# Causal attention inside a routed transformer block: scores from bf16 parts fetched through memory, changed to fp32 scores on four row tiles, all on chip

## The chip, the cores and the metric

One Trainium2 chip, one program on its 8 cores (two dies of four). The metric is the device time of the slowest core in microseconds. A core has TensorE (PE; PEld is its weight loads), VectorE (DVE), ScalarE (ACT), GpSimd (POOL) and SyncE (SP, which here only issues DMAs). Matmul results land in PSUM, eight banks of 512 fp32 columns on 128 partitions.

## The reference

```python
x = L0_attn_x                                   # (4, 512, 128)
mod = (silu(L0_c) @ L0_wmod).reshape(4, 6, 1, -1)       # sa, ca, ga, sb, cb, gb
ga, gb = sign * maximum(abs, 0.25)
h = layernorm(x) * (1 + ca) + sa
# attention: 16 heads of 8, rope, causal, softmax over keys in fp32
q, k, v = heads(h @ Wq.T), heads(h @ Wk.T), heads(h @ Wv.T)
q, k = q * cos + rotate_half(q) * sin, k * cos + rotate_half(k) * sin
probs = softmax(where(causal, q @ k.T / sqrt(8), -max))
x = x + ga * ((probs @ v) @ Wo.T)
h = layernorm(x) * (1 + cb) + sb
# expert choice: 8 experts, each takes its 128 best tokens of 512 by softmax(h @ gate_w.T)
x = x + gb * sum_over_experts(gating * (silu(x_in @ w_gate.T) * (x_in @ w_up.T)) @ w_down.T)
```

## The kernel before

Two cores share one of the four sequences. Both do the whole attention (512 tokens are T = 4 tiles of 128; H = 16 heads of HD = 8), and each works out 64 of the 128 output columns of the experts. The program is written by hand, one instruction stream per engine with semaphores between them, so each engine's order is the order in the code.

**Start.** SP loads x, c, all of wmod, the attention weights, the rope table and small constants. DVE normalises x, TensorE turns it over, and two halves of h_t feed the fp32 projections of q, half-turned q, k, half-turned k and v. DVE and POOL apply rope.

**Splitting.** q and k (fp32) are each written as a sum of three bf16 parts. A head's 8 dimensions, times combinations of parts, fill 96 rows; three more rows hold the row maximum of the scores, itself in three bf16 parts, against keys of -1. One bf16 matmul with 99 live rows of 128 then gives scores with the maximum already subtracted. The rows of heads 0 to 3 are made on chip by 0/1 matmuls (select_queries, select_keys). For heads 4 to 15 the parts are stored to a scratch in DRAM (qk_scratch) and read back, replicated, by load_rows, 12 DMAs issued by SP.

**Attention.** Heads go in pairs p = 0..7. For each pair there are two passes over the causal scores. max_scores(p, k) puts queries on the partitions, adds MASKED above the diagonal with one bf16 matmul for each tile and head, and DVE takes the row maxima out of PSUM (take_maxima). POOL splits the maxima in three (split_maxima). For pairs 0 and 1 they are placed by matmuls and copied by ACT; for pairs 2 to 7 they are turned by TensorE, copied by DVE to mx_rows, and SP carries them by DMA into q_rows (semaphore m_in). exp_scores(p, chunk) then computes the scores again with keys on the partitions, ACT takes exp into probs_mem, POOL zeroes the half above the diagonal, and weigh multiplies by v (fp32, 32 columns for each head, so four heads stand side by side as four column tiles of the array) into OUT_BANK. The order between the streams is written out in MAX_AFTER, SPLIT_AFTER, TURN_AFTER, WEIGH_AFTER and OUTPUT_AFTER. SP's queue holds, in this order: the loads, the stores of the parts, load_rows for groups 1, 2 and 3, and then for each pair 2..7 the wait for its maxima, their DMA, and one expert's 640 KB weights.

**End of attention and experts.** After the last pair: weigh_last, turns, division by the sum, projection with wo_gated, residual, second layer norm, router logits and softmax (affinity). TensorE runs warm_up matmuls on the identity in the gaps. Then the experts: rank_tokens, count, gather, gate, up, down and scatter, which the change leaves as they are, apart from where some buffers lie.

Of the kernel before, what the change touches and what calls it, by code (L numbers as in the profile page):

```python
# [30 lines left out]
G, HG = 4, 4  # L31
PAIRS, HP = 8, 2
LEAD = 2
PARTS = 3
RUN = (PARTS + 1) * HD
ROWS = PARTS * RUN
ROWS_M = ROWS + PARTS
SELECTED = HG

MAX_BANKS = ((4, 5), (6, 7))  # L40
SELECT_BANKS = ((0, 1, 5, 6), (2, 3, 7, 4))
OUT_BANK = 6

WARM_UP = (9, 1, 3, 7, 6, 2, 1, 6)
VW = 32
HALVES = (slice(0, S // 2), slice(S // 2, S))
# [5 lines left out]
CAUSAL = sum(S - 128 * t for t in range(T))  # L52


# [4 lines left out]
EXP_CHUNKS = [(0, 0, 1), (0, 1, 1), (1, 0, 1), (1, 1, 1), (2, 0, 2), (3, 0, 2)]  # L59
EXPS = len(EXP_CHUNKS)  # L60

EXP_BANKS = [4, 5] * (EXPS // 2) * 5 + [4, 5, 0, 1, 2, 3] * 2 + [0, 1, 4, 5, 4, 5]

MAX_CHUNKS = [(3,), (2,), (1, 0)]

MAX_STREAM = [(p, k) for p in range(LEAD, PAIRS) for k in range(len(MAX_CHUNKS))]
MAX_AFTER = ((-1, 1, 2, 3, 4), (0, 1, 2, 4, 5), (1, 2, 4), (0, 1, 4), (0, 1))


PLACE_AFTER, COPY_AFTER = (0, 2), (0, 2)
SPLIT_AFTER = {(0, 1): 2, (0, 3): 3, (1, 3): 4, (2, 2): 5, (3, 2): 6, (4, 2): 7}
TURN_AFTER = {(1, 0): 2, (2, 0): 3, (2, 5): 4, (3, 5): 5, (4, 4): 6, (6, 0): 7}


WEIGH_AFTER = {(2, 0): [(0, 0, 0, 2)], (2, 2): [(0, 0, 2, 4)], (2, 4): [(0, 1, 1, 4)],
# [5 lines left out]
LATE_COPY = (5, 4)  # L83
OUTPUT_AFTER = {(5, 0): 0, (6, 2): 1, (7, 2): 2}


def constants():
# [5 lines left out]
    rope = np.stack([np.repeat(cos, H, 0), np.repeat(sin, H, 0)], 1).astype(np.float32)  # L93
    slot_of_column = np.tile(np.arange(SLOTS, dtype=np.float16), (128, 1))
    token = np.arange(128)[:, None] + 128 * np.arange(T)[None, :]
    return {"rope": rope, "slot_of_column": slot_of_column, "tokens_after": (S - 1 - token).astype(np.float32)}


def build(nc, x, c_t, wmod, attn_w, gate_t, expert_w, rope, slot_of_column, tokens_after, out):
    with ExitStack() as ctx:  # L100
# [6 lines left out]

        qk_scratch = nc.dram_tensor("qk_scratch", (2, PARTS + 1, D, S), BF16, kind="Internal").ap()

# [10 lines left out]
        def probs(p, t):  # L120

            first, width = HP * sum(S - 128 * i for i in range(t)), S - 128 * t
            return probs_mem[:, p % 4, first:first + HP * width].rearrange("p (h s) -> p h s", h=HP)


        x_sb = sb("x_sb", [128, T, D])
        c_sb = sb("c_sb", [128, 1])
        wmod_sb = sb("wmod_sb", [128, 6 * D])
        attn_sb = sb("attn_sb", [128, 6, D])
        gate_sb = sb("gate_sb", [128, E])  # L130
        slot_number = sb("slot_number", [128, SLOTS], F16)
        after = sb("after", [128, T])
# [3 lines left out]
        mask = sb("mask", [128, 128], BF16)  # L136
        later = sb("later", [128, S], BF16)
        ones_b = sb("ones_b", [128, 1], BF16)
        select_q = sb("select_q", [128, SELECTED, RUN], BF16)
        select_k = sb("select_k", [128, SELECTED, PARTS, ROWS], BF16)  # L140
# [8 lines left out]

        stats = sb("stats", [128, 2, T, 6])  # L150
        work = sb("work", [128, 2, 5, T])
        mean = sb("mean", [128, 2, T])
        var = sb("var", [128, 2, T])
        rstd = sb("rstd", [128, 2, T])
        xn = sb("xn", [128, 2, T, D])
# [126 lines left out]
        def _(sp):  # L282
# [46 lines left out]
            for e in range(PAIRS - LEAD, E):  # L329
                load_expert(e)  # L330
# [1102 lines left out]
```

## Time and profile before

| | |
|---|---|
| runs | 140.80, 141.89, 146.50 us; median 141.89 |
| profiled execution | span of the slowest core (core 3) 140.9 us; no time around it is recorded |
| spans of the cores | 134.2 to 140.9 us |
| busy share | PE 79%, PEld 52%, DVE 60%, ACT 45%, POOL 35% |
| mean granted TensorE clock, core 3 | 0.927 of 2.4 GHz |

A span runs from a core's first to its last instruction. The time is that of the slowest core, so it is read beside the span of core 3. A PE busy share says little by itself, since matmuls overlap; what ended each wait says more. A group of fp32 matmuls is counted twice, since TensorE runs each as two instructions with a weight load apiece (transposes as one).

### The profile page before, as it was taken

The numbers are of one execution on the slowest core, as the hardware profiler recorded it, in microseconds if no ns is written. First come the engines' busy times: TensorE is split into PE (matmuls) and PEld (weight loads), VectorE is DVE, ScalarE is ACT, GpSimd is POOL, SyncE is SP. The second block draws the span as 40 slices with busy tenths as digits, with TensorE's granted clock in tenths as the row PEclk, the third lists the DMA queues.
The fourth block names the chain that finished last, engine by engine and source line by source line (L and its number), as shares of the span: only waits on it lengthen the run. The fifth ranks groups of instructions, "written<-read, shape, count | busy, mean of one in ns | idle before, by whom it ended". The sixth has DMA issues, their size and how long they took to land.

```text
span 140.9 us, 3067 instructions; the slowest of 8 cores (134.2 to 140.9 us)
## 1 busy us (share of the span) xinstructions
PE 111.4 (79%) x1115; PEld 72.9 (52%) x1115; DVE 83.9 (60%) x267; ACT 63.4 (45%) x125; POOL 49.0 (35%) x146
## 2 busy tenths in 40 slices
PE   4779989940088660499999999858999999999982
PEld 1156533520035330155533456534797999999970
DVE  2854697970039591047843145867868887798531
ACT  3729276630037450136769674666342432342420
POOL 7850594123002751015566241276003113321330
PEclk9999999995559999569999999997799999999999
DMA  4740007122211171150555690000000000000001
GB/s 84 245 129 0 0 0 261 38 97 88 84 79 78 74 208 77 48 179 9 188 137 212 212 383 3 0 0 0 5 0 2 5 0 7 0 5 0 0 7 37
DMA packets 4318, 10.50 MB, mean 74 GB/s; under 512 B 1039, under 2 KB 2191, under 8 KB 4303
## 3 DMA queue, kind: packets, MB, share of 16 engines
q1 hardware_dynamic: 4303, 10.30, 22.4%
q8 instruction: 9, 0.15, 0.4%
q14 instruction: 6, 0.05, 0.1%
HBM read 9.21 MB, written 1.05 MB: 73 GB/s over the span
## 4 chain that ended last, share of the span: by engine, by line
PE 57%; DMA 24%; DVE 8%; ACT 4%; SPq 2%; issue 2%; POOL 1%; DVEq 0%; POOLq 0%; ACTq 0%
DMA k_rows<-qk_scratch 10%; DMA q_rows<-mx_rows 7%; PE bank L1022 6%; PE bank L753 6%; PE bank L787 6%; PE bank L1010 5%; DMA wmod_sb<-in_wmod 4%; PE bank L730 4%; PE bank L982 4%; PE bank L652 4%; ACT probs_mem L566 3%; PE bank L1036 2%; PE bank L681 2%; PE bank L1052 2%; DMA qk_scratch<-parts 2%; PE bank L802 2%
## 5 line engine op out<-in xcount | busy, mean ns | idle before, releaser
L566 ACT ACTIVATE probs_mem<-bank 128x512 f32<-128x512 f32 (+2 forms) x48 | 23.5, 528 | 28.4 <-PE bank L753 27.9
L1173 DVE TENSOR_REDUCE mx<-bank 128x2 f32<-128x1024 f32 (+3 forms) x32 | 24.9, 821 | 16.6 <-PE bank L732 16.6
L730 PE MATMUL bank<-k_rows,q_rows 128*128 128x256 bf16 (+2 forms) x64 | 16.6, 327 | 10.3 <-DMA k_rows<-qk_scratch 9.8
L445 POOL TENSOR_SCALAR_AFFINE_SELECT probs_mem<-probs_mem 128x256 f32<-128x256 f32 x32 | 12.9, 407 | 31.4 <-ACT probs_mem L566 31.0
L753 PE MATMUL bank<-q_rows,k_rows 128*128 128x512 bf16 (+3 forms) x64 | 15.9, 320 | 6.9 <-DMA q_rows<-mx_rows 6.3
L1319 DVE SCALAR_TENSOR_TENSOR rotated<-bank,affinity,later 128x512 bf16<-128x512 f32 (+3 forms) x32 | 15.7, 545 | 0.9 <-PE bank L943 0.9
L652 PE MATMUL bank<-ident_b 128*128 128x512 bf16 x37 | 13.3, 499 | 2.0 <-POOL ident L341 2.0
L730 PEld LDWEIGHTS bank<-k_rows,q_rows 128*128 128x128 bf16 x64 | 6.7, 104 | 14.9 <-DMA k_rows<-qk_scratch 10.3
L753 PEld LDWEIGHTS bank<-q_rows,k_rows 128*128 128x128 bf16 x64 | 5.3, 100 | 15.9 <-issue 7.4
L732 PE MATMUL bank<-mask,ident_b 128*128 128x128 bf16 x64 | 12.7, 231 | 0.0
L482 POOL CAST y_parts<-y 128x64 bf16<-128x64 f32 x7 | 1.7, 236 | 27.9 <-DVE y L1365 27.9
L626 ACT ACTIVATE x_exp<-bank,modulate 128x128 f32<-128x128 f32 x8 | 3.7, 458 | 15.6 <-PE bank L982 15.6
L787 PE MATMUL bank<-probs_mem,v_sb 128*32 128x256 f32 (+2 forms) x120 | 9.8, 406 | 0.2 <-POOL probs_mem L445 0.2
L1010 PE MATMUL bank<-x_exp,weights 128*128 128x128 f32 x64 | 9.2, 287 | 0.0
L1022 PE MATMUL bank<-x_exp,weights 128*128 128x128 f32 x64 | 9.1, 286 | 0.0
L1022 PEld LDWEIGHTS bank<-x_exp,weights 128*128 128x128 f32 x64 | 7.7, 191 | 1.4 <-issue 1.4
L1356 DVE TENSOR_TENSOR rest<-bank,qk 128x512 f32<-128x512 f32 (+1 forms) x9 | 5.6, 631 | 4.2 <-PE bank L1022 3.9
L643 ACT ACTIVATE qk<-bank 128x512 f32<-128x512 f32 (+1 forms) x9 | 4.9, 550 | 6.8 <-PE bank L1010 6.8
L1010 PEld LDWEIGHTS bank<-x_exp,weights 128*128 128x128 f32 x64 | 7.7, 191 | 0.5
L652 PEld LDWEIGHTS bank<-ident_b 128*128 128x128 bf16 x37 | 4.5, 127 | 6.3 <-issue 3.0
L732 PEld LDWEIGHTS bank<-mask,ident_b 128*128 128x128 bf16 x64 | 6.7, 105 | 1.5 <-issue 0.7
L982 PE MATMUL bank<-onehot,xn_parts 128*128 128x128 bf16 x96 | 6.7, 219 | 0.1
(187 smaller groups left out, 207.0 us busy)
## 6 DMA issues: line engine op xcount, KB each, us to landing
weights<-in_expert_w SPq DMA_DIRECT2D x8, 640.0 KB, 5.0
q_rows<-qk_scratch SPq DMA_DIRECT2D x9, 128.0 KB
k_rows<-qk_scratch SPq DMA_DIRECT2D x3, 384.0 KB
probs_mem<-in_rope SPq DMA_DIRECT2D x1, 512.0 KB, 7.3
qk_scratch<-parts SPq DMA_DIRECT2D x1, 512.0 KB, 4.1
wmod_sb<-in_wmod SPq DMA_DIRECT2D x1, 384.0 KB, 6.3
qk_scratch<-parts SPq DMA_DIRECT2D x1, 384.0 KB, 2.9
x_sb<-in_x SPq DMA_DIRECT2D x1, 256.0 KB, 2.8
```

Of the source, the lines that this page charges most:

```text
L445: pool.affine_select(out=w, in_=w, compare_op=ALU.is_ge, fill=0.0, base=0, pattern=[[0, HP], [1, 128]], channel_multiplier=-1).then_inc(pr ...
L566: act.activation(probs(p, t)[:, j:j + heads, :], bank[:, slot, 0:heads * width].rearrange("p (h s) -> p h s", h=heads), ACT.Exp, scale=SCA ...
L652: pe.matmul(bank[:, k, :], ident_b[:, :], ident_b[:, :].unsqueeze(1).to_broadcast([128, T, 128]), start=True, stop=True)
L730: pe.matmul(at[:, :], q_rows[:, head, t * 128:(t + 1) * 128], k_rows[:, head, 0:keys], start=(t == tiles[0]), stop=False)
L732: last = pe.matmul(at[:, t * 128:keys], ident_b[:, :], mask[:, :], start=False, stop=(t == tiles[-1]))
L753: last = pe.matmul(bank[:, slot, j * width:(j + 1) * width], k_rows[:, head, t * 128:(t + 1) * 128], q_rows[:, head, t * 128:S], start=Tru ...
L787: last = pe.matmul(bank[VW * j:VW * (j + 1), OUT_BANK, first * 128:end * 128], v_sb[:, t, g * HG + j, :], probs(2 * g + j // 2, t)[:, j % ...
L982: last = pe.matmul(bank[:, 2, 0:SLOTS], xn_parts[:, t, n, :], onehot[:, e % 2, t, :], start=(t == 0 and n == 0), stop=(t == T - 1 and n == ...
L1010: last = pe.matmul(tiles_of(to)[:, k, :], weights[:, e, k * 128:(k + 1) * 128], x_exp[:, e % 2, :], start=True, stop=True)
L1022: last = pe.matmul(tiles_of(to)[:, k, :], weights[:, e, INNER + k * 128:INNER + (k + 1) * 128], x_exp[:, e % 2, :], start=True, stop=True)
L1173: last = dve.tensor_reduce(mx[:, p, :].rearrange("p (j t) -> p j t", t=T)[:, :, t], bank[:, 2 * slot:2 * slot + HP, first:first + 128 * (t ...
L1319: last = dve.scalar_tensor_tensor(out=beats[:, e % 2, t, 0:width], in0=bank[:, 0, t * 128:S], scalar=affinity[:, t, e:e + 1], in1=later[:, ...
```

## The change

Nothing goes through DRAM any more, and q and k stay fp32. The 16 heads lie as they come from the projection: row tile i (32 partitions) holds heads 4i to 4i+3. For set j (the j-th head of every row tile) q_sets[:, j] is q with the 24 other rows of each tile zeroed. k_kinds holds k twice, each with two rows that belong to other heads replaced by -1; the row maximum of a head goes into such a row of its q_sets. So a score is one fp32 matmul with 32 rows, and four row tiles of the array can work on four heads. Work goes in 11 units of (query tile, sets): two for tile 1, one for tile 0, four each for tiles 2 and 3. In each unit, TensorE computes max scores with masks in four pieces for each 128 queries (bf16, from two constants), DVE takes the maxima, turn_maxima turns them by fp32 matmuls with the identity, place_maxima adds them into q_sets, exp_scores makes the scores again with keys on the partitions in pieces of 128 keys by 128 queries, ACT takes exp, POOL masks, and weigh multiplies by v. Maxima of unit s + 2 go with exps of unit s, two row tiles each, then swapped. Seven PSUM banks rotate through a fixed list of uses. The second half of the tokens gets its rope, kinds and sets on POOL. The finishing of finished query tiles (heads, normed, project, centred, route) is put between units. wmod is loaded in two pieces, rope in two, small constants in one tensor that ACT's queue loads, and SP issues all expert weights at once. The statistics use bn_aggr in place of a chain of small steps. No warm_up stands any more after modulation(0), but for those between spread_affinity(0) and count(0).

```diff
+UNITS = [(1, (0, 1)), (1, (2, 3)), (0, (0, 1, 2, 3))] + [(t, (j,)) for t in (2, 3) for j in range(SETS)]
+def score_uses():
+    order = [("xn", 0), ("xn", 1)]
+    order += [(n, half) for half in range(2) for n in ("k", "k_turned", "q", "q_turned")] + [("v", 0)]
+    order += [("max", u, i) for u in range(2) for i in range(RT)] + [("turn", 0)]
+    for s in range(N_UNITS):
+        for i in range(RT):
+            order.append(("exp", s, i))
+            if s + 2 < N_UNITS:
+                order.append(("max", s + 2, (i + 2) % RT))
+        if s + 1 < N_UNITS:
+            order.append(("turn", s + 1))
+        order += FINISH_AFTER.get(s, [])
+    return order + TAIL
...
-        qk_scratch = nc.dram_tensor("qk_scratch", (2, PARTS + 1, D, S), BF16, kind="Internal").ap()
...
-            for p in range(LEAD, PAIRS):
-                sp.wait_ge(m_rows, p - LEAD + 1)
-                sp.dma_start(q_rows[ROWS:ROWS_M, p * HP:(p + 1) * HP, :].rearrange("p h s -> p (h s)"),
-                             mx_rows[:, p, :]).then_inc(m_in[p], 16)
-                load_expert(p - LEAD)
+            for e in range(E):
                 sp.dma_start(weights[:, e, :], expert_w[e]).then_inc(in_expert[e], 16)
...
+            def max_scores(u, i, n):
+                if n < steps:
+                    j = sets[n]
+                    last = pe.matmul(at[:, n, :], q_sets[rt, j, t * 128:(t + 1) * 128],
+                                     k_kinds[rt, j // 2, 0:128 * (t + 1)], start=(n == 0), stop=False)
+                else:
+                    slot, c = divmod(n - steps, RT)
+                    last = pe.matmul(at[:, slot, 128 * t + 32 * c:128 * (t + 1)],
+                                     shifted[rt, 96 - 32 * c:224 - 32 * c], causal[rt, 0:128 - 32 * c],
+                                     start=False, stop=(n == 5 * steps - 1))
+            def exp_scores(u, i, n):
+                if n == 0:
+                    when_read(pe, "turn", u)
+                    when_free(pe, "exp", u, i)
+                last = pe.matmul(at[:, slot, kt * 128:(kt + 1) * 128], k_kinds[rt, j // 2, kt * 128:(kt + 1) * 128],
+                                 q_sets[rt, j, t * 128:(t + 1) * 128], start=True, stop=True)
+            def turn_maxima(u):
+                for n, j in enumerate(sets):
+                    for i in range(RT):
+                        last = pe.matmul(bank[rows(i), k, n * 128:(n + 1) * 128],
+                                         maxima[:, u % 2, j * 128 + i * ROWS:j * 128 + (i + 1) * ROWS], ident[:, :],
+                                         start=True, stop=True)
...
+            for s in range(N_UNITS):
+                if s + 2 < N_UNITS:
+                    if UNITS[s + 2][0] == 2:
+                        pe.wait_ge(late_sets, 6)
+                    score_rows([(s, 0), (s, 1)], [(s + 2, 2), (s + 2, 3)])
+                    score_rows([(s, 2), (s, 3)], [(s + 2, 0), (s + 2, 1)])
                 else:
+                    score_rows([(s, i) for i in range(RT)], [])
+                if s + 1 < N_UNITS:
+                    turn_maxima(s + 1)
+                if s == 0: ...                  # the router's shift
                 else:
+                    weigh(s - 1)
+                for name, g in FINISH_AFTER.get(s, []):
+                    finish(name, g)
+            weigh(N_UNITS - 1)
+            for name, g in TAIL:
+                finish(name, g)
...                                             # VectorE, in step s
+                if s + 2 < N_UNITS:
+                    take_maxima(s + 2, 2)
+                    take_maxima(s + 2, 3)
+                if s + 1 < N_UNITS:
+                    place_maxima(s + 1)
+                if s + 2 < N_UNITS:
+                    take_maxima(s + 2, 0)
+                    take_maxima(s + 2, 1)
```

## Rows read from the trace of the kernel before

**Rows 1.** Stages: us, busy (x instructions) of each engine, PEclk, DMA share, GB/s.
```profile
0.00:24.00 24.00, 19.22 (x76) 9.83 (x76) 15.28 (x44) 13.04 (x18) 13.91 (x31) 1.00 0.35 102
24.00:39.40 15.40, 5.55 (x48) 3.52 (x46) 6.34 (x10) 4.36 (x8) 3.08 (x15) 0.75 0.25 79
48.00:58.30 10.30, 3.40 (x26) 1.82 (x26) 4.20 (x5) 1.93 (x5) 3.43 (x14) 0.88 0.38 120
58.30:83.35 25.05, 24.50 (x231) 11.63 (x235) 11.72 (x24) 16.67 (x35) 11.05 (x36) 0.92 0.51 172
87.40:95.70 8.30, 5.76 (x37) 3.35 (x33) 6.37 (x31) 5.22 (x18) 3.72 (x5) 1.00 0.00 0
95.70:140.90 45.20, 41.62 (x568) 35.92 (x568) 31.80 (x138) 15.09 (x29) 10.05 (x34) 0.96 0.02 5
```
**Rows 2.** The chain that ended last: start us, us, what.
```profile
25.74 13.64 DMA k_rows<-qk_scratch
...
47.93 10.34 DMA q_rows<-mx_rows
```
**Rows 3.** The same chain, pace of matmuls: start us, us, line, instructions.
```profile
78.00 0.44 PE bank L834 x4
...
83.35 1.01 PE bank L802 x32
...
91.58 0.81 PE bank L919 x8
...
98.89 0.26 PE bank L968 x10
...
111.00 1.09 PE bank L1010 x8
```
**Rows 4.** TensorE by line and form: busy us, mean ns.
```profile
L730 PE MATMUL bank<-k_rows,q_rows 128*128 128x512 bf16 x16 | 5.8, 410 | 10.1 <-DMA k_rows<-qk_scratch 9.8 <-ACT k_rows L539 0.2
L732 PE MATMUL bank<-mask,ident_b 128*128 128x128 bf16 x64 | 12.7, 231 | 0.0
L802 PE MATMUL bank<-probs_mem,v_sb 128*32 128x128 f32 x80 | 3.0, 277 | 0.0
```
**Rows 5.** VectorE by line and form.
```profile
L1173 DVE TENSOR_REDUCE mx<-bank 128x2 f32<-128x512 f32 x8 | 5.5, 689 | 1.5 <-PE bank L732 1.5
L1173 DVE TENSOR_REDUCE mx<-bank 128x2 f32<-128x256 f32 x8 | 3.3, 416 | 0.0
L1145 DVE TENSOR_TENSOR qk<-rotated 128x256 f32<-128x256 f32 x2 | 1.5, 770 | 0.0
L1232 DVE TENSOR_TENSOR x<-bank,x_sb 128x128 f32<-128x128 f32 x4 | 1.2, 289 | 0.3 <-PE bank L824 0.2
L1356 DVE TENSOR_TENSOR rest<-bank,qk 128x256 f32<-128x256 f32 x2 | 0.8, 418 | 1.6 <-PE bank L1022 1.6
L1356 DVE TENSOR_TENSOR rest<-bank,qk 128x512 f32<-128x512 f32 x7 | 4.8, 691 | 2.5 <-PE bank L1022 2.3
```
**Rows 6.** ScalarE and GpSimd by line and form.
```profile
L566 ACT ACTIVATE probs_mem<-bank 128x512 f32<-128x512 f32 x24 | 14.0, 600 | 21.4 <-PE bank L753 21.3
L566 ACT ACTIVATE probs_mem<-bank 128x384 f32<-128x384 f32 x16 | 7.8, 491 | 5.0 <-PE bank L753 4.6
L445 POOL TENSOR_SCALAR_AFFINE_SELECT probs_mem<-probs_mem 128x256 f32<-128x256 f32 x32 | 12.9, 407 | 31.4 <-ACT probs_mem L566 31.0
```
**Rows 7.** Order of time in the start: start us, us, engine, line.
```profile
6.14 1.80 DVE L1124 TENSOR_SCALAR xn<-x_sb,mean,rstd 128x128 f32<-128x128 f32 x4 [0.44 <-POOL rstd L356]
...
8.02 1.02 PE L661 MATMUL bank<-sc,wmod_sb 128*128 128x1 f32 x4 [2.02 <-DMA wmod_sb<-in_wmod]
...
11.41 1.91 PE L678 MATMUL bank<-h_t,attn_sb 128*128 128x256 f32 x4
...
23.68 0.39 PE L730 MATMUL bank<-k_rows,q_rows 128*128 128x512 bf16 x1
```

More of the change, by code:

```diff
@@ new lines, in first_part, with second_part @@
+            def first_part(g):
+                tiles = GROUPS[g]
+                act.wait_ge(rstd2_ready, g + 1)
+                act.wait_ge(centred_ready, tiles.stop)
+                for t in range(tiles.start, tiles.stop):
+                    last = act.activation(xn_parts[:, t, 0, :], x2_centred[:, t, :], ACT.Copy, scale=rstd[:, 1, t:t + 1])
+                last.then_inc(xpart1, 1)
+            def second_part(g):
+                tiles = GROUPS[g]
+                act.wait_ge(xrest, g + 1)
+                act.copy(xn_parts[:, tiles, 1, :], xn_rest[:, tiles, :]).then_inc(xpart2, 1)
@@ new lines, in turn_maxima @@
+            def turn_maxima(u):
+                t, sets = UNITS[u]
+                k = bank_of("turn", u)
+                for i in range(RT):
+                    when_read(pe, "max", u, i)
+                when_free(pe, "turn", u)
+                for n, j in enumerate(sets):
+                    for i in range(RT):
+                        last = pe.matmul(bank[rows(i), k, n * 128:(n + 1) * 128],
+                                         maxima[:, u % 2, j * 128 + i * ROWS:j * 128 + (i + 1) * ROWS], ident[:, :],
+                                         start=True, stop=True)
+                last.then_inc(full[k], 1)
@@ new lines, in weigh @@
+            def weigh(u):
+                t, sets = UNITS[u]
+                pe.wait_ge(masked, u + 1)
+                if sets[0] == 0:
+                    pe.wait_ge(o_copied, TILE_ORDER.index(t))
+                if u == 0:
+                    pe.wait_ge(shift_ready, 1)
+                    when_read(pe, "v", 0)
+                for n, j in enumerate(sets):
+                    for kt in range(t + 1):
+                        for i in range(RT):
+                            at = n * 128 * (t + 1) + kt * 128
+                            last = pe.matmul(bank[rows(i), OUT_BANK, (j // 2) * 128:(j // 2 + 1) * 128],
+                                             v_sb[:, kt, SETS * i + j, :], probs[:, u % 3, i, at:at + 128],
+                                             start=(j == 0 and kt == 0), stop=(j == SETS - 1 and kt == t))
+                last.then_inc(weighed, 1)
@@ L1196, in _, with take_maxima, place_maxima @@
-            for k in range(3):
-                take_maxima(0, k)
+            def take_maxima(u, i):
+                t, sets = UNITS[u]
+                when_full(dve, "max", u, i)
+                first = 120 * sets[0] + i * ROWS + 24
+                dve.tensor_reduce(maxima[:, u % 2, first:first + 120 * (len(sets) - 1) + 1:120], score_bank("max", u, i),
+                                  AX.X, ALU.max).then_inc(free[bank_of("max", u, i)], 1)
+            def place_maxima(u):
+                t, sets = UNITS[u]
+                when_full(dve, "turn", u)
+                own = q_sets[:, sets[0]:sets[-1] + 1, t * 128:(t + 1) * 128]
+                k = bank_of("turn", u)
+                dve.tensor_tensor(own, own, bank[:, k, 0:128 * len(sets)].rearrange("p (j n) -> p j n", j=len(sets)),
+                                  ALU.add).then_inc(free[k], 1)
```

1231 lines of the change are left out of this document (503 added, 728 removed), and 5 rows, old and new, of the table WEIGH_AFTER.

## The prediction

> **What bounds the kernel now.** I read first the spans, then the chain that ended last, then the stages, and last the costs by line and form. The chain shows what no busy share does: two of its links are DMAs, 13.64 us for the keys of heads 4 to 15 coming back from the scratch, and 10.34 us for the first row of maxima of pair 2, which moves 6 KB [rows 2]. That DMA stands on SP's queue behind megabytes of load_rows. The stages say the same: from 24.0 to 39.4 us TensorE is busy 5.55 of 15.4 us, from 48.0 to 58.3 us 3.40 of 10.3 us, and in both the granted clock is below full [rows 1]. Only from 58.3 to 83.35 us does the loop run as written, TensorE busy 24.50 of 25.05 us. The rest is a start of 24 us, an end of attention and router of 8.3 us (87.4 to 95.7), and 45.2 us of experts, where TensorE is busy 41.62 us. So before = 24 + 63.4 (attention to 87.4) + 8.3 + 45.2 = 140.9.
>
> The change takes away the two DMA links (24.0 us of 140.9) and rewrites everything between 0 and 95.7 us. So I build the new time from a start, an attention and an end, and leave the experts.
>
> **The start.** Before, TensorE waits until 8.02 us for all 384 KB of wmod, has the first projections from 11.41 us and the first max score at 23.68 us [rows 7]. Now 128 KB of wmod is enough. The layer norm then decides: before, its four tiles run 6.14 to 7.94 us [rows 7], and the first two suffice for half 0. I put the first projection at 8.2 us. The eight half projections cost as much streaming as before: the row of L678 has four instructions of 256 columns in 1.91 us, partly queued behind others; I take 3.6 us for all 16, then 2 us for v and the gates: 13.8 us. Beside it DVE does, for half 0, four products of 256 columns at 0.418 us, two sums at 0.770 us and three small scalings, 4 us from 9 us [rows 5], so it is ready in time. POOL's late half (six TENSOR_TENSOR and six scalings of 256 columns, nearer 0.75 than 0.4 us each, some 7 us from 12 us) is first needed in step 1, after 24 us: hidden. Splitting, selecting and blanking go. First max score at **13.8 us** (13 to 16), against 23.68.
>
> **TensorE in the attention.** The nearest rows for tiled fp32 are those of weigh_last: 32 instructions of 128 columns on four column tiles in 1.01 us, **31.6 ns** each; without tiling the gate matmuls take 1.09/8 = 136 ns and transposes 0.44/4 = 110 ns [rows 3]. No row shows row tiles; the bounds are 31.6 ns (all four at work) and 110 to 136 ns (one at a time). I take 31.6: what is tiled is the same array with the same stream length, and program order there is also two instructions on one tile, then the next tile, and it still ran four wide.
> - exps: 160 matmuls = 320 instructions x 31.6 = 10.1 us.
> - maxima: 64 matmuls with 128 to 512 columns, as many columns in all (20,480), so 10.1 us too.
> - masks: 256 bf16 matmuls. With a stream of one column, ten full bf16 loads and matmuls took 0.26 us [rows 3], so 26 ns is the least; within one tile they come one after another behind the max. The records give 231 ns for one mask matmul and 277 ns for one of weigh_last [rows 4], but these are lengths in the pipeline, eight or nine times the pace of the latter, and no cost. I take 60 ns, two tiles at a time, mostly beside nothing: about 5 us (3 to 9).
> - turns: 64 matmuls, 32 columns of weights, 128 x 31.6 = 4.0 us. weigh: 320 x 31.6 = 10.1 us, as before.
> - finishing put into the loop: some 30 full-width instructions at 110 to 136 ns, 4 us.
>
> Sum 43 us, from 13.8 us. To this come waits. (a) Before step 0, DVE must take the first eight pieces of maxima at 0.689 us each [rows 5], and TensorE has only unit 1 to do: 3 us idle. (b) Each step ends with a turn, whose place_maxima the next exps wait for; weigh(s - 1) covers it. The third piece of the next step wants a bank that take_maxima frees 0.29 + 0.69 us plus latencies after the turn; weigh covers 1.0 us of this. With the changes of tile shape I take 0.3 us a step, 3 us. (c) After the last exps, ACT has about one piece left and POOL a mask (407 ns for 256 columns [rows 6], so 0.8 us for 512): 1.5 us. Attention ends at 13.8 + 43 + 3 + 3 + 1.5 = **64.3 us**.
>
> The other engines have less: DVE 28 x 0.689 + 16 x 0.553 (between the rows of 512 and 256 columns) = 28.1 us of maxima, 3.8 us of place_maxima (0.418, 0.691 and 0.289 us by width), 4 us of finishing: 36 us. ACT 28 x 0.600 + 16 x 0.491 = 24.7 us and 3 us of copies; POOL 12.8 us of masks [rows 5, 6]. DVE is near enough to TensorE that waits of either cost something; that is what (b) holds.
>
> **End and experts.** The old end takes 8.3 us for four tiles [rows 1]; the new one has only tile 3 left but adds a copy and a turn of all heads and works through one chain. I take 8.3 us (7 to 10). The chain through bn_aggr is shorter on DVE, and the maxima's chains on POOL are gone. The warm_up matmuls in this stage are gone too; the rows show 0.75 of full clock where TensorE idled [rows 1], so the end and the first expert can run partly at 1.2 GHz: 1.5 us (0 to 4). Experts 45.2 us. SP now issues all weights at the beginning, 5.2 MB; at the 120 to 170 GB/s of the rows they land before 50 us, long before use. Cost nothing, and nothing queues behind them but the output.
>
> Sum: 64.3 + 8.3 + 1.5 + 45.2 = 119.3 us of span. The median shown (141.89) lies 1.0 us over the profiled span (140.9), so **120.3 us**.
>
> **A rule beside the rows.** The Trainium skill, TensorE: Matmul & The Clock Gate, part 3 on packing small matmuls, gives 3.07 times for four row tiles with 512 columns. The column tiles here give 110/31.6 = 3.5 times [rows 3]. With the rule's figure the 20 us of scores would be 23 us, an estimate, and the time 123 us.
>
> **Rivals.**
> 1. *Weight loads show* (likely second). Each 128-column fp32 load costs 101 ns when nothing hides it: 0.81/8 for the router matmuls, whose stream is 8 columns [rows 3]. A weigh load has only 32 columns, so its row doesn't say whether a 128-column load hides behind the stream of its own row tile. In full width it mostly does: 136 ns for load and stream, against 101 + 110 one after the other. If it doesn't in row tiles, an exp tile takes 8 x 0.1 = 0.8 us more in each half step, of which 0.25 us lies beside the masks: 22 x 0.55 = 12 us, **132 us**. The same page of the Trainium skill says that loads overlap running matmuls only when the row group differs; by that rule this rival would hold. The full-width rows don't agree with it.
> 2. *Row tiles load one after another* (the slow side). If a 128-column load occupies one path for all row tiles, the 448 of the scores cost 448 x 0.101 = 45.2 us and the 256 of the masks 0.05 each, 12.8 us; with 14.1 us of turns and weigh, attention lasts 72 us and 6 us of waits; 13.8 + 72 + 6 + 8.3 + 45.2 + 1.0 = **146 us**. It decides from about 85 ns for each load upwards, as attention may last 73.6 us to equal before. Against it: four column tiles start their loads and streams together. The change would then still remove the DMAs, and give the gain away.
> 3. *Everything overlaps better*: masks at 26 ns, no waits in (b), end in 7 us: 43 - 3, -3, -1.3, -1.5, **112 us**.
> 4. *The clock stays at its lower level through the attention*, because 32-row matmuls count as little work: 43 us at half speed would add 20 to 40 us, **145 us** or more. The column-tiled stretch around 83 us had full clock, so I give it little.
>
> **How the numbers follow.** Forecast as built (116 to 126 us) 0.57; rival 1 0.16; rival 3 0.14; rival 2 0.08; rival 4 0.05. The range leaves out rivals 2 and 4 and the far end of 3: 112 to 137. Within 2% of before (139.1 to 144.7; about what a measurement of this kernel can tell from no change) lies only a mixture of rivals 1 and 2, or 4 at its lightest: 0.06; slower 0.09; faster 0.85.
>
> **What would show it.** Right: the chain holds no DMA after the inputs; the first max score is near 14 us; exp_scores instructions start every 30 to 36 ns in bursts of four; step period 3.3 to 4.2 us; attention over near 64 us, affinity near 73 us, experts 45 us. Rival 1: bursts of exps 200 ns apart instead of 110. Rival 2: loads of different row tiles start 100 ns apart. Rival 4: granted clock 0.5 in the loop. Wrong in another way: POOL late with the second half's sets in step 1, or DVE busy without a gap from 16 to 60 us, which would make it the bound and the time 118 to 128 us.

## The result, and the profile after

The changed kernel takes 146.76 us (median; 146.32 to 147.62), against 141.35 for the kernel before on the same chip: ratio 1.040 [1.033, 1.047], **slower by 4%**. The forecast was 120.3 us with a range of 112 to 137. The profiled execution has a span of 145.4 us on core 6. (In some executions one or two neighbouring pairs of cores of the kernel before also run at a granted clock of 0.81; ratios here are taken from executions without it where the kernel has such.)

The stages of core 6, in the columns of [rows 1] (length; busy time and instructions of TensorE, its loads, VectorE, ScalarE, GpSimd; granted clock; DMA share; GB/s): the start, five stretches of attention at different clocks, the end, the experts.

```profile
0.00:14.05 14.05, 11.57 (x57) 8.05 (x57) 10.11 (x29) 7.21 (x15) 6.35 (x21) 0.98 0.82 216
14.05:25.16 11.11, 9.77 (x260) 8.07 (x259) 8.29 (x19) 2.17 (x4) 8.05 (x13) 0.81 0.99 327
25.16:37.06 11.90, 11.65 (x220) 10.18 (x220) 5.81 (x13) 4.34 (x8) 1.83 (x4) 0.72 0.08 31
37.06:51.32 14.26, 14.26 (x259) 10.61 (x258) 7.94 (x18) 5.78 (x14) 3.75 (x7) 0.81 0.01 2
51.32:64.45 13.13, 11.02 (x178) 7.97 (x178) 7.49 (x19) 4.19 (x9) 2.33 (x4) 0.81 0.01 2
64.45:85.05 20.60, 18.56 (x274) 14.49 (x273) 5.64 (x18) 8.42 (x23) 4.43 (x8) 0.61 0.01 2
85.05:93.20 8.15, 3.42 (x11) 2.39 (x12) 3.01 (x15) 3.26 (x13) 2.71 (x7) 0.51 0.00 0
93.20:145.40 52.20, 48.52 (x564) 42.33 (x564) 32.47 (x138) 15.49 (x30) 8.95 (x34) 0.76 0.01 4
```

Read the clock column first. Before, the stages that carried the work had 0.92 to 1.00 [rows 1]. Now nothing after 14.05 us is above 0.81. The experts show it best, for nothing in them was changed: the same work took 45.2 us at 0.96 and takes 52.20 at 0.76. The page's row of the clock, in 40 slices of 3.6 us, says it for the whole span, and the spans say it for all cores:

```profile
PEclk9998888668888888875556865555788888888888
```
```profile
core 0: 141.2 us, clock 0.776
...
core 6: 145.4 us, clock 0.755
core 7: 141.5 us, clock 0.776
```

0.81 of 2.4 GHz is neither of the clock's two levels (1.2 and 2.4 GHz): the records of the granted clock give 1.00 from 4.9 to 7.0 us on, and from 11.9 to 12.5 us on 0.81 to the last instruction on all eight cores, broken only by stretches at 0.50. (A core's records begin with its first change of clock. The views print 1.00 ahead of it, but nothing was recorded there: the nine warm-ups at the start of core 6 take 4.02 us, 447 ns each, where five later ones in experiment 10 take 1.24 us, 248 ns each.) The second view is the chain that ended last (start us, us, what):

```profile
14.05 1.28 PE bank L642 x16
15.71 3.74 DVE maxima L1008 x6
...
31.20 1.05 PE bank L704 x32
```
```profile
61.16 0.29 DVE q_sets L1017
61.45 1.20 DVE maxima L1008 x2
62.65 0.39 DVE stats L1041 x2
63.04 0.23 DVE moments L1044 x2
...
63.46 0.40 DVE x_centred L1048 x2
```
```profile
74.09 2.02 PE bank L661 x32
76.69 1.71 PE bank L704 x32
80.08 0.60 ACT probs L473
...
83.02 0.65 POOL probs L357
83.72 1.30 PE bank L704 x32
```
```profile
106.17 1.29 PE bank L853 x8
```

No DMA is in it: the two links of [rows 2] are gone. What stands there instead is TensorE's own work at a low clock. The same 32 instructions of L704 take 1.05 us where 0.81 is granted and 1.71 at 0.50, and eight gate matmuls of the experts 1.29 us, where they took 1.09 [rows 3]. In the middle is a pause of TensorE: from 61.14 to 63.99 us it waits for VectorE, which takes two maxima and then the layer norm of tiles 0 and 1 (L1041 to L1048), because step 7 ends with the transposes of the centred tiles. Behind it the clock is 0.50 from 64.9 to 78.6 us. At the end of the attention the chain is ScalarE's (L473) and GpSimd's (L357), with TensorE waiting.

### The profile page after: what moved, and what is told of

It is laid out like the page before. It is cut to its first block, busy times and chain, and to the rows that moved or that the text cites. A ratio compares the mean times of both kernels' runs of the same rounds, so it can differ in the third digit from the quotient of the medians.

```text
span 145.4 us, 4392 instructions; the slowest of 8 cores (141.2 to 145.4 us)
## 1 busy us (share of the span) xinstructions
PE 128.8 (89%) x1803; PEld 104.1 (72%) x1803; DVE 80.8 (56%) x266; ACT 50.9 (35%) x114; POOL 38.4 (26%) x92
## 4 chain that ended last, share of the span: by engine, by line
PE 81%; DVE 9%; ACT 3%; issue 3%; POOL 1%; POOLq 0%; DVEq 0%; ACTq 0%
PE bank L661 15%; PE bank L853 8%; PE bank L704 7%; PE bank L642 7%; PE bank L865 7%; PE bank L825 5%; PE bank L646 4%; PE bank L686 4%; DVE maxima L1008 3%; PE bank L879 3%; PE bank L585 3%; PE bank L895 3%; PE bank L615 3%; PE bank L833 2%; PE bank L792 2%
## 5 line engine op out<-in xcount | busy, mean ns | idle before, releaser
L473 ACT ACTIVATE probs<-bank 128x512 f32<-128x512 f32 (+1 forms) x44 | 22.8, 560 | 44.2 <-PE bank L661 44.2
L642 PE MATMUL bank<-k_kinds,q_sets 32*128 32x256 f32 (+3 forms) x128 | 35.5, 567 | 0.1
L1008 DVE TENSOR_REDUCE maxima<-bank 128x1 f32<-128x384 f32 (+3 forms) x44 | 26.0, 636 | 10.7 <-PE bank L646 10.7
L661 PE MATMUL bank<-q_sets,k_kinds 32*128 32x128 f32 x320 | 30.8, 349 | 1.1 <-DVE q_sets L1017 0.6
L661 PEld LDWEIGHTS bank<-q_sets,k_kinds 32*128 32x128 f32 x320 | 25.2, 239 | 5.4 <-issue 4.3
L357 POOL TENSOR_SCALAR_AFFINE_SELECT probs<-probs 128x512 f32<-128x512 f32 x16 | 9.9, 635 | 49.4 <-ACT probs L473 49.4
L1122 DVE SCALAR_TENSOR_TENSOR beats<-bank,affinity,later 128x512 bf16<-128x512 f32 (+3 forms) x32 | 15.7, 545 | 1.4 <-PE bank L786 1.4
L642 PEld LDWEIGHTS bank<-k_kinds,q_sets 32*128 32x128 f32 x128 | 13.9, 218 | 2.9 <-ACT probs L473 2.0
L704 PE MATMUL bank<-probs,v_sb 128*32 128x128 f32 x320 | 14.0, 329 | 2.0 <-POOL probs L357 2.0
L646 PE MATMUL bank<-bits_sb 32*128 32x64 bf16 (+3 forms) x256 | 14.4, 212 | 0.0
L646 PEld LDWEIGHTS bank<-bits_sb 32*128 32x128 bf16 x256 | 11.9, 103 | 2.9 <-issue 2.3
L704 PEld LDWEIGHTS bank<-probs,v_sb 128*32 128x32 f32 x320 | 11.4, 134 | 2.6 <-POOL probs L357 2.2
```

Source lines behind the costliest of these rows:

```text
L357: last = pool.affine_select(out=w, in_=w, compare_op=ALU.is_ge, fill=0.0, base=0, pattern=[[0, RT], [1, 128]], channel_multiplier=-1)
L473: act.activation(probs[:, u % 3, i, 0:width(u)], bank[:, bank_of("exp", u, i), 0:width(u)], ACT.Exp, scale=SCALE).then_inc(free[bank_of("e ...
L642: last = pe.matmul(at[:, n, :], q_sets[rt, j, t * 128:(t + 1) * 128], k_kinds[rt, j // 2, 0:128 * (t + 1)], start=(n == 0), stop=False)
L646: last = pe.matmul(at[:, slot, 128 * t + 32 * c:128 * (t + 1)], shifted[rt, 96 - 32 * c:224 - 32 * c], causal[rt, 0:128 - 32 * c], start=F ...
L661: last = pe.matmul(at[:, slot, kt * 128:(kt + 1) * 128], k_kinds[rt, j // 2, kt * 128:(kt + 1) * 128], q_sets[rt, j, t * 128:(t + 1) * 128 ...
L704: last = pe.matmul(bank[rows(i), OUT_BANK, (j // 2) * 128:(j // 2 + 1) * 128], v_sb[:, kt, SETS * i + j, :], probs[:, u % 3, i, at:at + 12 ...
```

## The experiments

Sixteen kernels ran, on five chips (13 is the changed kernel once more). A count given with each is of **neighbouring pairs of cores (0-1, 2-3, 4-5, 6-7)** whose mean clock shows the 0.81 level, over all executions of that kernel: the two cores of a pair always went together, and the pairs went separately, so the pair is what can be counted. (Pairs of one execution are not independent trials: in experiment 6 cores 4 to 7 fell in all six executions.) The changed kernel has 16 of 16.

**1. The weights later.** SP waits for weigh of step 4 ahead of the expert loads.

```
             sp.dma_start(wmod_sb[:, 2 * D:], wmod[:, 2 * D:]).then_inc(in_mod_late, 16)
+            sp.wait_ge(weighed, 5)
             for e in range(E):
```

> The changed kernel, with the eight loads of expert weights held on SyncE until weigh has run for five units (some 51 us) and not issued in the first microseconds. In the changed kernel all cores are granted 0.81 of the clock from about 12.5 us on, while the weights come in at some 330 GB/s; before, TensorE had the full clock there and the DMA was idle. Theory A (the transfers together with the matmuls bring the lower clock): the clock stays at 1.00 until at least 50 us, attention's busy steps shrink by a fifth (some 8 us), and the time falls to 130 to 138 us. Theory B (TensorE's own work brings it, whatever the DMA does): 0.81 from 12 to 13 us as now, and 145 to 148 us.

145.06 us (143.35 to 145.38), 14 of 28 pairs at 0.81. In the profiled execution cores 0 to 3 fell to it near 13 us and cores 4 to 7 didn't, which gives the same program at both clocks side by side:

```profile
core 0: 141.1 us, clock 0.777
...
core 3: 141.2 us, clock 0.777
core 4: 133.8 us, clock 0.884
...
core 6: 131.1 us, clock 0.908
core 7: 133.9 us, clock 0.885
```

The slowest core sets the time, so one pair at 0.81 is enough to lose it. Transfers at 330 GB/s aren't needed for the lower clock, but they make it likelier: with the weights early the same chip had 39 of 40 and 16 of 16 pairs at 0.81 (experiments 2 and 3). And core 6 tells what the prediction missed besides the clock; its attention, end and experts are:

```profile
14.23:75.91 61.68, 55.37 (x1176) 43.01 (x1175) 35.09 (x84) 25.04 (x58) 20.64 (x33) 0.94 0.29 88
75.91:84.05 8.14, 3.34 (x11) 2.34 (x12) 3.01 (x15) 3.27 (x13) 2.90 (x8) 0.52 0.00 0
84.05:131.06 47.01, 43.15 (x564) 37.50 (x564) 31.93 (x138) 15.51 (x30) 9.18 (x34) 0.90 0.01 5
```

Core 3, at 0.81 in the same execution, gives the other side, attention and experts:

```profile
13.35:80.85 67.50, 62.33 (x1176) 48.50 (x1175) 35.35 (x84) 25.04 (x58) 20.66 (x34) 0.78 0.27 80
...
89.00:141.19 52.19, 48.52 (x564) 42.30 (x564) 32.48 (x138) 15.50 (x30) 8.96 (x34) 0.76 0.01 4
```

**2. The centred tiles later.** The transposes of group 0 move from step 7 to behind step 8, its router to step 9, so that TensorE doesn't wait for the layer norm. ScalarE's copy of the turned tiles moves one step with them.

```
-FINISH_AFTER = {..., 7: [("centred", 0)], 8: [("heads", 1), ("route", 0)], 9: [("normed", 1)], ...}
+FINISH_AFTER = {..., 8: [("heads", 1), ("centred", 0)], 9: [("normed", 1), ("route", 0)], ...}
```

> The changed kernel, with the turn of the centred tiles 0 and 1 put behind step 8 and their router logits behind step 9 (one step later each). In step 7 TensorE stands for 3 us until VectorE has the centred tiles, and right after it the granted clock is 0.5 for 14 us (64.9 to 78.6 us). Theory A (this pause brings the half clock): both go, step 7 loses 2 to 3 us, steps 8 and 9 shrink from 9.6 and 4.7 us to about 6 and 3 us, 139 to 142 us. Theory B (the half clock comes whatever the pause): only the 2 to 3 us, or nothing if the waits turn up later, 143 to 147 us.

141.91 us (140.6 to 142.64), ratio to before 1.004 [0.998, 1.009], 39 of 40 pairs at 0.81. The pause and the stretch at 0.50 behind it are gone, 4.9 us under the 146.76 of the changed kernel on another chip. The clock of 0.81 stays.

**3. Warm-ups in the end.** warm_up(3, OUT_BANK) behind each of the seven finishing steps of TAIL.

```
             for name, g in TAIL:
                 finish(name, g)
+                warm_up(3, OUT_BANK)
```

> The changed kernel, with three warm-up matmuls (identity, 512 columns, into the free bank 7) behind each of the seven items at the end of attention. Now the clock is 0.5 from 85.4 to 102.5 us, over this end and the first expert. If idle gaps of TensorE bring it: clock 0.81 through the end and the first expert, end shorter by about 0.5 us, first expert by 2 us, 143 to 145 us. If the warm-ups only stand in the way of the chain: 147 to 149 us.

147.49 us (145.94 to 148.74), ratio 1.047 [1.027, 1.067], 16 of 16 pairs at 0.81. The stretch at 0.50 over the end shrinks to 3.4 us (four of the eight cores have a second one of 3.4 us behind it), and nothing is gained: the added matmuls stand in the chain of the end, which grows from 8.15 to 10.0 us.

**4. The kernel before with its weights early.** All expert loads issued ahead of the parts' stores.

```
+            for e in range(E):
+                load_expert(e)
             sp.wait_ge(q_part3, 2)
...
-                load_expert(p - LEAD)
-            for e in range(PAIRS - LEAD, E):
-                load_expert(e)
```

> The kernel before, with all eight loads of expert weights issued ahead of the stores of the parts instead of one for each pair. Theory A (transfers beside dense matmuls bring 0.81): the clock falls to 0.81 between 12 and 25 us in this kernel too, and stays there in the experts, which then take 50 us and not 45. Theory B (it is the changed kernel's fp32 matmuls): full clock in the dense stretches as before. In both the scratch's transfers wait behind 5 MB, so the time is longer by 10 to 16 us in the attention, less what the maxima's DMAs gain since no weights stand before them: 142 to 158 us.

152.7 us (146.27 to 155.09), ratio 1.041 [1.015, 1.066]. At full clock its cores take 143.0 us in the median (before: 137.2), since the loads of rows now queue behind 5.2 MB. 4 of 20 pairs at 0.81, where the kernel before had 10 of 52 on that chip: its transfers ran at 275 to 341 GB/s from 8 to 25 us, as the changed kernel's did (271 to 347), and in this kernel that alone brought no larger a share of pairs to 0.81.

**5. No warm-ups at the start** (with edit 2).

```
-WARM_UP = (9, 2, 3, 2, 2, 2, 3, 5)
+WARM_UP = (1, 0, 3, 2, 2, 2, 3, 5)
```

> Run e2 (centred tiles one step later, 141.9 us) with 1 and 0 warm-up matmuls where it has 9 and 2, so TensorE is nearly idle before its first real matmul near 6 us; the weights come in at once, as in the changed kernel. Theory A (the step to 0.81 near 12 to 13 us follows from how densely all cores' TensorE work in the first 13 us): fewer neighbouring pairs of cores go to 0.81, those that don't take 125 to 130 us, and the start is longer by 2 to 4 us since the projections run at half clock. Theory B (the long stream of transfers beside any dense matmul brings it): all pairs still at 0.81, some microseconds later than now, 143 to 146 us.

135.14 us (134.5 to 145.51), 2 of 24 pairs at 0.81. The two executions with such a pair took 145.2 and 145.5 us, the other four 134.5 to 135.5. **Ten warm-up matmuls fewer, 6.8 us under experiment 2** (on another chip).

**6 and 7. Edits 1 and 2 together, and with them no warm-ups at the start.**

> Run e2 with the expert weights held back as in e1. If the two edits are independent: pairs of cores at 0.81 in about half of the cases, with spans near 136 to 139 us; the other cores at full clock take 125 to 128 us (133 us less the 5 us that e2 gained, less what a full clock gives step 8 and 9). The slowest of eight cores still lies in a pair at 0.81 in nearly every execution: 139 to 141 us.

> Run e6 (centred tiles later, weights held back) with 1 and 0 warm-ups at the start. Theory A (density of matmuls in the first 13 us, with the transfers adding to it): no pair of cores goes to 0.81, all at 1.00 after the first half-clock microseconds: 128 to 132 us, clearly under the 140.8 us of before. Theory C (dense fp32 matmuls bring it wherever they first come at full clock, here in the attention near 20 us): 0.81 as now but later, 139 to 144 us.

With the warm-ups 141.38 us (140.59 to 142.59), 12 of 24 pairs at 0.81. Without them **133.48 us** (132.97 to 135.03), 0 of 20 pairs, ratio to before **0.938 [0.930, 0.947]**: the fastest kernel of the study, 6% under before. The attention and the experts of its core 1:

```profile
14.74:71.72 56.98, 52.75 (x1176) 40.99 (x1175) 35.02 (x84) 25.05 (x58) 20.29 (x32) 1.00 0.32 95
...
79.88:126.93 47.05, 43.15 (x564) 37.49 (x564) 31.93 (x138) 15.49 (x30) 9.16 (x34) 0.90 0.02 5
```

TensorE is busy 52.75 of 56.98 us here, as densely as in the changed kernel (65.3 of 71.0), with full clock throughout on this core; so a dense attention isn't what brings 0.81 either. What the missing warm-ups cost is little: the projections run at half clock at first (the records reach 1.00 at 10.1 to 12.5 us, and the sixteen take 5.27 us on core 7), and the first max score is at 15.07 us on the slowest core, against 14.05. Its slower cores (0, 2, 5 and 7, near 130 to 131 us) have one more stretch at 0.50, within 66 to 74 us, behind a pause of TensorE in step 9: their attention takes up to 61.5 us.

**8. One warm-up in the end** (on kernel 6).

> Run e6 with one warm-up matmul behind each of the seven items at the end of attention (e3 had three, and stood in the chain's way). Clock 0.5 over the end and the first expert goes as in e3 or not; if one is enough: 2 us less than e6 on cores of the same clock, 134 to 137 us on the cores at 0.81; if not: as e6 within 1 us.

141.88 us (141.32 to 144.8), 14 of 24 pairs at 0.81; kernel 6 beside it 141.38. Nothing gained.

**9. Only the warm-ups left out of the changed kernel**, the edit of 5 alone.

> The changed kernel with one number pair changed: one warm-up matmul at the start in place of nine, none in place of two; the weights still load at once and the centred tiles of group 0 are still turned in step 7. Theory (the dense start of TensorE, warm-ups and then projections without a gap of more than half a microsecond, brings the granted clock of 0.81): nearly all cores stay at 1.00 from 12 us on, and the kernel takes about 5 us (the pause of step 7 with its stretch at 0.50) more than the kernel with both edits, 138 to 142 us. Rival (it was the shorter pause in step 7, or both together, that kept the clock): most cores at 0.81, 144 to 148 us.

139.62 us (136.66 to 147.0), ratio to before 0.974 [0.963, 0.984]; 1 of 40 pairs at 0.81. As the theory had it: the clock is back, and the pause of step 7 still costs, as half clock of 10 to 20 us at different places on different cores. This is the changed kernel with little but the 0.81 taken away (its first scores come up to 2 us later): some 3% faster than before, with an interval of 1.6 to 3.7%.

**10. The kernel before with a dense start.** More warm-ups fill the gaps until its projections run.

```
-WARM_UP = (9, 1, 3, 7, 6, 2, 1, 6)
+WARM_UP = (12, 5, 5, 7, 6, 2, 1, 6)
```

> The kernel before with more warm-up matmuls at the start (12, 5 and 5 in place of 9, 1 and 3), so that its TensorE has no gap between 2 and 13 us as in the changed kernel; its transfers are as before, 245 GB/s at most and for a few microseconds. Theory that the dense start alone brings 0.81: at least half of the neighbouring pairs at 0.81 from 13 us on, against 1 of 28 on that chip or 10 of 52 on the other, and those cores 6 to 9 us longer. Rival (the dense start must come together with what only the changed kernel has, transfers at 330 GB/s or matmuls on row tiles right behind): as few pairs as the kernel before, and 1 to 3 us more for the added matmuls.

140.47 us (139.64 to 142.9), ratio 0.994 [0.990, 0.999], **0 of 40 pairs at 0.81**. The theory that a dense start alone does it falls.

**11. Warm-ups in the end where the clock is full** (kernel 7 with the edit of 3).

> The kernel with late centred tiles, late weights and no warm-ups at the start, plus three warm-up matmuls after each of the seven finishing steps behind the last weigh. In the earlier trial of such warm-ups the cores were at 0.81 and nothing was gained. If the half clock of the end and the first expert (17 us at 0.50) is what costs, and the cores now stay at 1.00: the stretch at 0.50 shrinks to some 3 us and the kernel gains 2 to 4 us, 129.5 to 131.5 us. Rival (the warm-ups stand in the chain of the end and eat what the clock gives, or bring the 0.81 clock): within 1 us of the kernel without them, or above 137 us.

133.78 us (132.72 to 136.26), 0 of 16 pairs; kernel 7 had 133.48. The clock does as expected; the page's row shows only single slices of 5:

```profile
PEclk9999999999999999999959958996899999999998
```

The time doesn't: between the last weigh and the first spread of affinity its core 3 needs 10.05 us (75.47 to 85.52), where core 7 of kernel 7 needs 8.14 (76.59 to 84.73), and the experts give back 0.6 us of these 1.9 (46.1 us from there to the end, against 46.7). The rival was right twice (3 and 11).

**12. The kernel before, dense start and early weights**: edits 4 and 10 together.

> The kernel before with both things at its start that the changed kernel has: the added warm-up matmuls (12, 5, 5), so that TensorE has no gap from 2 to 13 us, and all expert weights loaded at once, so that transfers run at 250 to 340 GB/s from 7 to 25 us. The late loads of rows then queue as before and the kernel itself takes 143 us or so at full clock. Each alone left the clock alone (0 of 40 pairs with the warm-ups, 4 of 20 with the weights, against 15 of 156 in the kernel before). If density and transfers together are what brings 0.81: at least half of the pairs, and then above 149 us. If it is something else in the changed kernel's start (its sixteen half projections in a row, or the row tiles behind them): as few pairs as with the weights alone, under 1 in 4.

153.75 us (152.15 to 154.91). 16 of 36 pairs at 0.81, which lies between the two marks set for it, in every execution at least one, against 6 of 28 for before on the same chip; in the profiled execution two cores fell at 14.3 and 14.5 us and stayed there to the end but for stretches at 0.50. This was on another chip than 4 and 10, so four more ran together on one.

**13 to 16. On one chip**: the changed kernel, 10 and 12 once more, and the changed kernel with one wait more.

```
+            pe.wait_ge(in_mod_late, 16)
             pe.wait_ge(in_qk, 16)
             for half, columns in enumerate(HALVES):
                 when_read(pe, "xn", half)
```

> The changed kernel as it is, as the reference for the three beside it, since the shares of cores at 0.81 have so far come from different chips. All pairs of cores at 0.81, as in its first four executions; 146 to 148 us.

> The kernel before with the denser start (12, 5, 5) once more, now beside the others on one chip. If density of TensorE alone has no effect: no larger a share of pairs at 0.81 than the kernel before on this chip. If the first trial only had a quiet chip: two or three times the share of the kernel before.

> The kernel before with the denser start and the weights at once, beside the others on one chip. If the two together raise the share: 4 in 10 of the pairs again, clearly over both the kernel before and the kernel with the denser start alone. If the 16 of 36 were the chip: as many as the kernel before has here.

> The changed kernel with its warm-ups and its early weights, and one wait more: TensorE waits for the last part of wmod, which lands near 11 us, ahead of the first projection, which otherwise starts at 8.3 us. So a pause of 2 to 3 us stands between the warm-ups and the projections. If it is the unbroken run from the warm-ups into the projections that brings 0.81: hardly a pair at 0.81 and, with a start 2.5 us later, about 137 to 141 us. If the warm-ups themselves do it, or what comes behind the projections: all pairs at 0.81 and 148 to 150 us.

| kernel | us | pairs at 0.81 |
|---|---|---|
| before | 140.5 to 150.45 | 16 of 84 |
| 14: before, dense start | 140.64 | 0 of 40 |
| 15: before, dense start and early weights | 153.83 | 8 of 28 |
| 13: changed | 146.69 | 16 of 16 |
| 16: changed, with a wait | 141.92 | 0 of 44 |

Experiment 16 is the sharpest. A kernel with **a wait added** that delays its first projection from 8.30 to 11.84 us on the slowest core is 4.8 us faster than the one without (ratio to before 0.996 [0.989, 1.003]). Its start on the slowest core (start us, us, engine, line; in brackets the idle time and what ended it):

```profile
1.97 3.89 PE L585 MATMUL bank<-ident_b 128*128 128x512 bf16 x9 [1.97 <-POOL ident L303]
...
6.49 1.16 PE L607 MATMUL bank<-ident,xn 128*128 128x128 f32 x4
11.84 3.78 PE L616 MATMUL bank<-h_t,attn_sb 128*128 128x256 f32 x8 [4.18 <-DMA wmod_sb<-in_wmod]
```

and that of the changed kernel, where sixteen half projections stand in a row from 8.30 us:

```profile
1.97 4.02 PE L585 MATMUL bank<-ident_b 128*128 128x512 bf16 x9 [1.97 <-POOL ident L303]
5.78 0.85 PE L594 MATMUL bank<-sc,wmod_sb 128*128 128x1 f32 x4
6.49 0.78 PE L585 MATMUL bank<-ident_b 128*128 128x512 bf16 x2
7.11 0.68 PE L607 MATMUL bank<-ident,xn 128*128 128x128 f32 x4
8.30 3.69 PE L615 MATMUL bank<-h_t,attn_sb 128*128 128x256 f32 x16 [0.51 <-ACT h_t L441]
```

With the wait the clock falls to 0.50 between 9 and 12 us and is 1.00 again from 14 to 17 us, and no core falls to 0.81. So it isn't the warm-ups by themselves. Common to this kernel and to 5, 7 and 9 is that the projections no longer run at full clock from beginning to end: in 5, 7 and 9 the records reach 1.00 only at 10.0 to 13.2 us. The row tiles behind them aren't the cause of the fall, since in the changed kernel each core falls (11.9 to 12.5 us) before its first score (13.4 to 14.1 us). What is shown is that in this kernel the 0.81 comes with the unbroken run, warm-ups and then projections at full clock, and that a break at either end of it takes it away. **What stays open**: why a start as dense in the kernel before does not (0 of 80 pairs in two trials), and with early weights does in part (24 of 64, against 22 of 112 for before on the same two chips, which is more, but on the chip of 15 alone, 8 of 28 against 16 of 84, hardly told apart). The kernel before has its gap ahead of the modulation and projects with 6 instructions of 512 columns and 4 of 256; the changed one has 16 of 256, each with its load, and VectorE, ScalarE and transfers beside them. None of these was tried alone.

## Why the prediction was wrong, point by point

**The start**: right in size. First max score at 14.05 us, forecast 13.8; 16 projections in 3.69 us, forecast 3.6. But the 1.91 us that the forecast read for four of them, "partly queued behind others", was half clock: core 3 of the kernel before has its first record of 1.00 at 14.8 us, and core 6, with 1.00 from 6.2 us on, takes 1.06 us for the same four.

**No DMA in the chain**: right; 24 us of links went. The attention as a whole gained little by it: 61.7 us at full clock, against 63.4 before with both links in it.

**Row tiles** (the 31.6 ns of the exps, rivals 1 and 2): right in mechanism and size. Four exps of different row tiles start together every 133 ns where 0.81 is granted and every 111 ns at full clock, 33 and 28 ns an instruction; 128-column loads hide behind the stream of their own tile, and the loads of two row tiles start 7 ns apart. So neither loads that show nor loads one after another cost the time. The page of the Trainium skill quoted in the prediction (TensorE: Matmul & The Clock Gate, part 3) ties a load's overlap to a row group other than the running one; these rows don't agree with it.

**The granted clock**: the step that failed. The sum reckoned with full clock in every stage but the last, allowed "1.5 us (0 to 4)" for 1.2 GHz in the end and the first expert, and "Experts 45.2 us" as before. It also put the early weights at "Cost nothing": they landed at some 330 GB/s, not at 120 to 170, and with them 87 of 88 pairs fell to 0.81 in the kernels that start as this one does (changed, 2, 3 and 13), with the weights late 40 of 76 (1, 6 and 8). Rival 4 had the right place but the wrong level and reason: not 0.50 because the array does little, with a chance of 0.05, but 0.81 after a dense start, on every core and in the experts too. That its 145 us, and the 146 us of rival 2, lie near the measured 146.76 is luck.

Experiment 1 puts a price on it within one execution. Its core 3 at 0.81 and its core 6 at full clock have the same time at 0.50 (6.8 us in the attention, 17 us over the end and the first expert). The attention takes 67.50 against 61.68 us and the experts 52.19 against 47.01, so the 0.81 costs 5.8 + 5.2 = **11.0 us**. Core 6 of the changed kernel has 71.0 us of attention (14.05 to 85.05): the other 3.5 us are more time at 0.50, 17.1 us in place of 6.8, which not all its cores have (cores 0 to 2, 4 and 7: 67.5 to 68.2 us of attention).

The Trainium skill, TensorE: Matmul & The Clock Gate, part 1, states a peak-current limit that takes a die to 13/16 of 2.4 GHz, 1.95 GHz, when a third core of it starts dense matmuls, holds it while the load lasts, and advises to budget sustained all-core dense matmuls with it. The level agrees (0.81). The rest agrees in part: here single pairs of cores fell (experiment 12, cores 4 and 5 alone), the clock stayed down to the program's end through stretches in which TensorE idled (busy 3.42 of the 8.15 us of the end), and kernel 7 ran dense fp32 matmuls on all eight cores for 57 us and more without 0.81. By that rule the 43 us of TensorE's attention would have been 9.9 us longer and the experts at most 9.6 us, with TensorE busy 41.62 us in them [rows 1]. With the 5.2 us measured for the experts, or that 9.6, the forecast would have been 135 or 140 us, an estimate.

**Attention at full clock**: the other mis-sized term, 61.7 us where 13.8 to 64.3 was 50.5. Of the 11.2 us:
- Some 4.7 us are the wait for the centred tiles, which no term had, and half clock behind it: 61.68 in experiment 1, 56.98 in core 1 of kernel 7.
- About 1 us more than (a): VectorE's first pieces stand in the chain for 4.0 us (3.68 and 0.34), forecast 3.
- About 3 us more than (c), of which 2.2 us are shown. "ACT has about one piece left" was wrong: steps 9 and 10 have no maxima to do, TensorE's exps run ahead, and ScalarE is the chain. In kernel 7, core 1, the last weigh starts 3.66 us after the last exp, not 1.5 (the rest is an estimate: ScalarE is the chain from 62.97 to 66.03 us already):

```profile
67.00 0.60 ACT probs L474
...
68.81 0.98 ACT probs L474 x2
...
69.95 0.65 POOL probs L358
...
70.64 1.12 PE bank L705 x32
```

- The rest, some 2.5 us, lies in the steps, by what is left of the sum: scores, masks and turns. One step of it, in kernel 7, with the last masks standing alone at 75 ns each and a turn of 8 instructions at 45 ns, against 60 ns for two tiles at a time, and 31.6:

```profile
40.81 0.30 PE bank L647 x4
41.11 0.36 PE bank L687 x8
41.47 0.66 PE bank L705 x24
42.12 0.58 PE bank L721 x4
```

A part of it may be a wait of the fourth piece of maxima in a step: its bank, eight uses later in a ring of seven, is that of the same step's first exps. That wasn't tried.

**The end**: 8.15 us, forecast 8.3. **Its clock**: mechanism right and of the size foreseen. The end at 0.52 is no longer than forecast, since its chain is waits; the first expert is what pays, 47.0 against 45.2 us, 1.8 us, forecast 1.5.

Together: 119.3 + 0.4 (start) + 11.2 (attention) - 0.2 - 1.5 (end, no more than 8.14) + 1.8 (experts) = 131.0 at full clock, which is core 6 of experiment 1 (131.06). 11.0 for the 0.81 and 3.5 for more time at 0.50 give 145.5 (measured 145.4). The sum closes because its terms were taken from these two traces; it is no check of its own. So of 26 us missed, 11.0 are the 0.81, 3.5 more half clock on the slowest core, and 11.2 the attention, with the half clock behind its pause. With little but the 0.81 taken away the change is some 3% faster than before (experiment 9), and with the pause mended and the weights late as well 6% (experiment 7).

## What to carry to other kernels

In an eight-core kernel, look at the granted clock of every core in every stage before adding up durations, and ask what removing idle time will do to it. Here warm-ups that ran on into full-width projections without a break came with a lower clock for the whole program, and leaving them out, or one wait, gave it back; the kernel before, made as dense, kept its clock, so it has to be tried. Check the last steps of a pipelined loop by themselves, since the engine that is never the bound in the middle (here ScalarE) is it where the others run out of work. A finishing step put into a loop costs its waits beside its instructions: place it where what it reads has been ready for a step.

## What the runs showed of the hardware

- A granted clock of 0.81 that falls on neighbouring pairs of cores together, at 12 to 15 us of the program in every profiled execution that showed it, and stays to the end but for stretches at 0.50: 8 to 11 us of 130 to 140 (medians over cores on the chip of experiment 1: 137.2 and 145.6 for the kernel before, 132.3 and 141.6 in experiment 1).
- It depends on the chip and the execution for the kernel before (22 of 112 pairs on two chips, 10 of 52, 4 of 76 and 1 of 28 on three others), and hardly on them for the changed kernel (32 of 32 on two chips).
- It isn't a matter of dense work as such: kernel 7 has TensorE busy 52.75 of 56.98 us in the attention of core 1 at 1.00, and none of its cores at 0.81 in any execution (four have a stretch at 0.50 near the end of the attention).
- The views of the profile print a granted clock of 1.00 ahead of a core's first record of it. In kernels 5, 7 and 9 that record comes at 10.0 to 13.2 us, and the sixteen projections from 8.00 us take 5.27 us on core 7 of kernel 7, against 3.69 in the changed kernel, whose records begin at 4.9 to 7.0 us.
- Four row tiles of 32 rows in fp32 run four wide at 28 ns an instruction of 128 columns (full clock), as column tiles do [rows 3]; program order doesn't keep them from it, though it issues two instructions on one tile and then the next.
